# Closing weights split three blocks into the context half's last group, a second bank for odd tiles, and an ending in written-out order with GpSimd weighing five products

**Profiler page.** How to read it: one execution, slowest core, us unless ns; L and a number is a source line. 1 busy time by engine, 2 the same in 40 slices (tenths; PEclk the granted TensorE clock), 3 DMA queues, 4 the chain that set the end, 5 groups by cost and what they waited for, 6 DMA issues and landing times. The chain is left out here.

```text
span 1006.4 us, 19300 instructions
## 1 busy us (share of the span) xinstructions
PE 940.8 (93%) x6934; PEld 885.3 (88%) x6934; DVE 742.5 (74%) x1704; ACT 584.8 (58%) x1243; POOL 357.4 (36%) x512
## 2 busy tenths in 40 slices
PE   8999999899899999999999999999996999999864
PEld 8899998588899999997788999999996989999764
DVE  7678777577687888865566677776588489898874
ACT  6356666432477777762345766665575466666431
POOL 4515555508334443315632000000026345544461
PEclk9999999999999999999999999999998999999987
DMA  8200000111588888824212000001000000000000
GB/s 239 84 1 1 1 1 1 42 44 63 185 262 265 266 259 253 262 95 129 63 42 85 1 1 2 1 2 43 1 22 2 1 12 22 20 14 23 21 22 21
DMA packets 50949, 72.38 MB, mean 72 GB/s; under 512 B 5489, under 2 KB 33777, under 8 KB 50865
## 3 DMA queue, kind: packets, MB, share of 16 engines
q1 hardware_dynamic: 45152, 55.81, 18.1%
q0 software_dynamic: 5024, 14.42, 4.2%
q10 hardware_dynamic: 688, 1.05, 0.3%
HBM read 59.34 MB, written 11.93 MB: 71 GB/s over the span
## 5 line engine op out<-in xcount | busy, mean ns | idle before, releaser
L2118 PE MATMUL wide<-V_hi,pt 128*128 128x258 f32 x400 | 117.7, 294 | 5.4 <-DVE pt L2722 5.4
L2120 PE MATMUL wide<-V_hi,pt 128*128 128x258 f32 x400 | 114.8, 287 | 0.0
L2119 PE MATMUL wide<-V_lo,pt 128*128 128x256 f32 x400 | 114.3, 286 | 0.0
L2118 PEld LDWEIGHTS wide<-V_hi,pt 128*128 128x128 f32 x400 | 77.3, 193 | 6.0 <-DVE pt L2722 5.8
L2579 POOL TENSOR_SCALAR V_hi<-rows 128x256 fp32r<-128x256 f32 (+1 forms) x9 | 8.9, 984 | 202.8 <-PE bank L2120 202.0
L2119 PEld LDWEIGHTS wide<-V_lo,pt 128*128 128x128 f32 x400 | 77.9, 195 | 0.2
L2120 PEld LDWEIGHTS wide<-V_hi,pt 128*128 128x128 f32 x400 | 77.5, 194 | 0.0
L43 PE MATMUL bank<-rx_hi,expert_w_hi 128*128 128x256 f32 x256 | 73.6, 287 | 1.6 <-PEq L1100 1.6
L45 PE MATMUL bank<-rx_hi,expert_w_lo 128*128 128x256 f32 x256 | 71.5, 279 | 0.0
L44 PE MATMUL bank<-rx_lo,expert_w_hi 128*128 128x256 f32 x256 | 71.5, 279 | 0.0
L503 POOL DMA_INDIRECT rxr<-token_rows,lists x39 | 56.8, 1457 | 27.6 <-issue 14.9
(11 more groups left out here) (527 smaller groups left out, 3639.6 us busy)
## 6 DMA issues: line engine op xcount, KB each, us to landing
sraw<-w1T SPq DMA_DIRECT2D x14, 512.0 KB, 4.6
sraw<-w3T SPq DMA_DIRECT2D x14, 512.0 KB, 4.9
sraw<-w2T SPq DMA_DIRECT2D x14, 512.0 KB, 5.0
raw_even<-w1T SPq DMA_DIRECT2D x11, 512.0 KB, 4.4
raw_even<-w3T SPq DMA_DIRECT2D x11, 512.0 KB, 5.0
raw_even<-w2T SPq DMA_DIRECT2D x11, 512.0 KB, 5.0
routed_results<-rys POOLq DMA_DIRECT2D x15, 256.0 KB, 4.5
X<-x SPq DMA_DIRECT2D x4, 512.0 KB, 6.6
```

The costliest lines, as they stand in the source:

```text
L2118: pe.matmul(dst[:, 0:D + 2], hi[:, x], v_hi(k), start=opens(n) and j == 0, stop=False)
L2119: pe.matmul(dst[:, 0:D], hi[:, x], v_lo(k), start=False, stop=False)
L2120: m = pe.matmul(dst[:, 0:D + 2], lo[:, x], v_hi(k), start=False, stop=closes(n) and k == keys_of(n)[-1])
```

**Starting point.**

| what | us |
|---|---|
| time, median of 3 runs (lowest, highest) | 1010.18 (1009.96, 1013.87) |
| the profiled execution: time | 1008.3 |
| the profiled execution: span | 1006.4 |
| PE (TensorE matmul) busy | 940.8 (93%) |
| DVE (VectorE) busy | 742.5 (74%) |
| ACT (ScalarE) busy | 584.8 (58%) |
| POOL (GpSimd) busy | 357.4 (36%) |

**Computes.**

```python
def L1_xattn(char_emb, subword_emb, ...):       # 2048 tokens (layer-normed), 1601 context rows
    char2sub = softmax(Q_char @ K_sub.T * scale) @ V_sub     # tokens look at the context
    sub2char = softmax(Q_sub @ K_char.T * scale) @ V_char    # context rows look at the tokens
    sub2char = interp_linear(sub2char, L_char)               # 1601 rows -> 2048
    gate = sigmoid(concat(char2sub, sub2char) @ Wg.T + bg)
    return gate * char2sub + (1 - gate) * sub2char
def L1_ffn(x, gate_W, expert_W, out_W):         # x is layer-normed by the caller
    p = softmax(x @ gate_W.T)                   # 8 gates
    cnt = counts of (p > 0.3) as an index 0 or 1             # so experts 0 and 1 alone count
    scale = cnt * p
    return einsum(x @ expert_W, scale) @ out_W.T
x = x + L1_xattn(layernorm(x), ctx, ...)
x = x + L1_ffn(layernorm(x), ...)
```

**Modification.**

- The four closing weights (gate weights, two folded expert products, gate logits) are split into rounded part and remainder at blocks 7, 8 and 9 of the context half's last group and at block 1 of the token half; before, at blocks 2 to 5 of the token half. The second expert's weights now come last.
- Odd tiles are interpolated into another PSUM bank (`banks[2]`) and one block earlier. GpSimd builds its interpolation weights four tiles ahead, and inverts tile i-1's variance behind the mix of tile i.
- From the fourth-last block of the last group but one on, the loops stop, and every engine follows a list of its own. Tiles 13 to 15 get places of their own for their tokens, tile 15 its own gate input, tiles 11 to 15 two alternating places for the normed tile; tiles 14 and 15 have their second product in banks of its own.
- For tiles 9 to 13 GpSimd does the weighing and subtraction of the first expert product in two instructions; VectorE did it in one.

```diff
+                def second_bank(i):
+                    return weighted_bank[i - 14] if i >= 14 else xb(i)
+                def ib(i):
+                    return jb(i) if i % 2 == 0 or i >= 13 else banks[2]
+                LATE = [first[SG - 1] + 7, first[SG - 1] + 8, first[SG - 1] + 9, NSB + 1]
...
                     def interpolate(i):
-                        dst = jb(i)[:, 0:D]
+                        dst = ib(i)[:, 0:D]
...
-                        if b == 2 and real(v):
+                        if b == 1 and real(v):
                             interpolate(v)
...
-                    for n in range(NBLK):
+                    for n in range(END_AT):
                         b, u, v = post(n)
                         weighted(n)
...
-                    turn(LAST - 1)
-                    second_product(LAST - 3)
...
-                    first_products(LAST)
-                    second_product(LAST)
+                    turn(11)
+                    weighted(END_AT)
...
+                    weighted(END_AT + 9)
+                    weighted(END_AT + 10)
+                    interpolate(14)
+                    first_products(11)
+                    turn(14)
+                    second_product(10)
+                    interpolate(15)
+                    x_turn(12)
+                    turn(15)
+                    gate(14)
+                    second_product(11)
+                    first_products(12)
+                    gate(15)
+                    x_turn(13)
+                    second_product(12)
+                    first_products(13)
+                    x_turn(14)
+                    second_product(13)
+                    first_products(14)
+                    x_turn(15)
+                    first_products(15)
+                    second_product(14)
+                    second_product(15)
...
-                        if NSB + 2 <= n < NSB + 6:
+                        if n in LATE:
...
+                    def join_first(i):
+                        part, weight = first_product[:, i % 2, 0:D], sc3[:, i % 2, 0:1]
+                        pool.wait_ge(soft, 6 * i + 6)
+                        pool.tensor_scalar(part, part, weight, None, ALU.mult).then_inc(weighed, 1)
+                        pool.wait_ge(weighed, i - 8)
+                        pool.tensor_tensor(token(i), part, token(i), ALU.subtract).then_inc(joined, 1)
```

More of the change, by code:

```diff
@@ L1837, in cross_phase, with gin @@
                 mx, spread_out = rows[:, 0:512], [rows[:, 512:640], rows[:, 640:768], rows[:, 384:512]]
+                def gin(i):
+                    if i == LAST:
+                        return (pt[:, (END_AT + 8) % 3, k, :].rearrange("p (c n) -> p c n", n=P) for k in range(2))
+                    return gin_hi, gin_lo
                 def xt(i):
@@ L1855, in cross_phase @@
                 EW = raw[:, 2048:3072].rearrange("p (e n) -> p e n", e=2)
-                xn = raw[:, 0:D]
+                xn_of = [raw[:, 0:D], rows[:, 0:D]]
                 first_product = raw[:, D:3 * D + 2 * E].rearrange("p (k n) -> p k n", k=2)
@@ L1938, in cross_phase @@
                     ctx, "row_known tent_step tent_done rows_high rows_copied rows_split")
[L1939 to L1942, removed]
+                (between, copied, mixed, turned, in_high, in_low, gated, biased, squashed, scaled, moved, stat, gathered, inv, normal,
+                 x_turned, x_high, x_low, first_done, first_kept, soft_top, soft_less, soft, soft_exped, second_done, added, weighed, joined, out_done,
+                 stored) = sems(
+                    ctx, "between copied mixed turned in_high in_low gated biased squashed scaled moved stat gathered inv normal "
+                         "x_turned x_high x_low first_done first_kept soft_top soft_less soft soft_exped second_done added weighed joined out_done "
+                         "stored")
                 score_bank = [wide[:, 1024:1536], wide[:, 1536:2048]]
@@ L1947, in cross_phase @@
                 LAST = NT - 1
+                END_AT = first[NG - 1] - 4
                 def jb(i):
-                    return score_bank[0] if i == LAST else banks[0]
+                    return score_bank[i - 13] if 13 <= i < LAST else banks[0]
                 def xb(i):
-                    return score_bank[1] if i == LAST else banks[1 + i % 2]
+                    return mb if i == 14 else banks[1] if i == LAST else banks[1 + i % 2]
+                def second_bank(i):
+                    return weighted_bank[i - 14] if i >= 14 else xb(i)
+                def ib(i):
+                    return jb(i) if i % 2 == 0 or i >= 13 else banks[2]
                 UNITS = ([("k", b, h) for b in range(3) for h in range(DC)] + [("v", i, 0) for i in range(8)]
@@ L1996, in token_back @@
                     def token_back(i):
-                        sp.dma_start(token(i), kept[i * P:(i + 1) * P, :]).then_inc(x_back[i % 4], 16)
+                        sp.dma_start(token(i), kept[i * P:(i + 1) * P, :]).then_inc(x_back[i % 4 if i < 13 else i - 9], 16)
                     sp.wait_ge(low_done, first[SG - 1] + 3)
@@ L2013, in _ @@
                         sp.wait_ge(stored, 16 * (i + 1))
-                        if i + 4 < NT:
+                        if i <= 8:
                             token_back(i + 4)
+                        if i == 7:
+                            sp.wait_ge(low_done, first[NG - 2] + 1)
+                            for k in range(13, NT):
+                                token_back(k)
                 @blk.tensor
@@ L2143, in turn @@
                         pe.wait_ge(copied, i + 1)
+                        if 0 < i < 13:
+                            pe.wait_ge(biased, i)
                         for t, src in enumerate((c2s, inter)):
@@ L2160, in x_turn @@
                         pe.wait_ge(normal, i + 1)
-                        if i == 1:
-                            pe.wait_ge(finished, NC)
-                        elif 1 < i < LAST:
+                        if i % 2 and i < 11:
+                            pe.wait_ge(copied, i + 3)
+                        elif i == 14:
+                            pe.wait_ge(lowered, NBLK)
+                        elif i == LAST:
+                            pe.wait_ge(out_done, 13)
+                        elif 1 < i:
                             pe.wait_ge(out_done, i - 1)
                         for c in range(DC):
-                            m = pe.transpose(xb(i)[:, c * P:(c + 1) * P], xn[:, c * P:(c + 1) * P], ident[:, :])
+                            m = pe.transpose(xb(i)[:, c * P:(c + 1) * P], xn_of[i % 2 if i > 10 else 0][:, c * P:(c + 1) * P], ident[:, :])
                         m.then_inc(x_turned, 1)
@@ L2245, in _ @@
                                 spread_turn(g)
-                    turn(LAST - 1)
-                    second_product(LAST - 3)
[L2248 to L2258, removed]
-                    first_products(LAST)
-                    second_product(LAST)
+                    turn(11)
+                    weighted(END_AT)
+                    spread_turn(NG - 1)
+                    weighted(END_AT + 1)
+                    gate(11)
+                    weighted(END_AT + 2)
+                    x_turn(10)
+                    weighted(END_AT + 3)
+                    interpolate(12)
+                    first_products(9)
+                    interpolate(13)
+                    turn(12)
+                    first_products(10)
+                    weighted(END_AT + 4)
+                    turn(13)
+                    weighted(END_AT + 5)
+                    gate(12)
+                    weighted(END_AT + 6)
+                    second_product(9)
+                    weighted(END_AT + 7)
+                    gate(13)
+                    weighted(END_AT + 8)
+                    x_turn(11)
+                    weighted(END_AT + 9)
[21 more added lines that the diff above has]
+                    second_product(15)
                 @blk.scalar
@@ L2398, in copy @@
                             act.wait_ge(turned, i - 1)
-                        act.activation(inter[:, i % 2, :], jb(i)[:, 0:D], ACT.Copy).then_inc(copied, 1)
+                        act.activation(inter[:, i % 2, :], ib(i)[:, 0:D], ACT.Copy).then_inc(copied, 1)
                     def normalise(i):
                         act.wait_ge(inv, 3 * i + 3)
-                        if i:
+                        if i == 11:
+                            act.wait_ge(max_turned, NG)
+                        elif i > 11:
+                            act.wait_ge(x_turned, i - 1)
+                        elif i:
                             act.wait_ge(x_turned, i)
-                        act.activation(xn, token(i), ACT.Identity, bias=SHIFT[:, i:i + 1],
+                        act.activation(xn_of[i % 2 if i > 10 else 0], token(i), ACT.Identity, bias=SHIFT[:, i:i + 1],
                                        scale=RSTD[:, i:i + 1]).then_inc(normal, 1)
@@ L2444, in early_step @@
```

(203 more changed lines are left out.)

115 lines of the change are left out of this document (56 added, 59 removed).

**Outcome.** Run time went down by 3.0%.

The changed kernel takes 980.79 us (median of 4 runs, 979.74 to 981.41), the kernel before 1010.07 us (4 runs): ratio 0.9701, 95% interval 0.9676 to 0.9726, or 29.3 us less. Its profiled execution took 981.41 us with a span of 979.6 us.

A forecast was written before the change was run, and what follows sets the result against it. TensorE was taken to bound the token half until about 950 us, then the last tiles' closing chain. 1010 us less 10 us in the ending and 3 us at the seam gave 997 us, range 985 to 1009.

The forecast's parts named there:

- In the ending some 30 us are lost, 16 can be had, 10 are taken: Last 66.4 us: TensorE idle and lowered clock lose about 30 us; some 16 us recoverable, 10 us counted.
- The border at 950 us: Token half: TensorE bounds it until about 950 us, after that the closing chain of the last tiles does.
- Held-back products fill the waits: Ending: second products of tiles 10 and 11 and first of 11, after the last attention block, fill waits; within the 10 us.
- The tail is the last tiles passing one after the other: Ending: tiles 13 to 15 pass singly while TensorE waits for token split (8.7 us) and normed tile (5.8 us).
- Own banks and token places take away waits between tiles: Ending: separate banks and token places remove waits between tiles; no size of its own, within the 10 us.
- VectorE sheds five additions: Ending: VectorE is relieved of five additions of 0.49 us each, counted within the 10 us.
- The seam, where the token half begins, gives 3 us: Start of token half: moving weight splits away takes instructions such as a 1.31 us one off the chain; 3 us.
- In the middle nothing: Middle of the token half, where TensorE is nearly full: no gain expected.
- The rival, 1016 us, with the attention blocks starved by the lists: Last eleven attention blocks starve behind unready VectorE or ScalarE instructions, clock falls: about 1016 us; slower by over 0.5%: 0.10.

**Why the prediction was right in direction and wrong in size.**

The main cause: the order, in all engines' lists, of the last eleven attention blocks and of the closing steps around them. With the same places and the same work in the old order the kernel took 1000.2 us, in the new order 980.4 us. The other 9 to 11 us of the 29.3 us came from what the loops changed: the weight splits moved into the context half alone gave 1007.7 us against 1010.1 us, and the odd tiles' bank with the earlier interpolation brought that to 999.0 us.

The prediction said 997 us, 985 to 1009; measured were 980.8 us. Point by point:

- *In the ending some 30 us are lost, 16 can be had, 10 are taken.* This term of the sum failed most, by its size: counted from the start of the token half's last two groups, the ending shrank from 84.8 to 63.8 us, by 21.0 us. Two errors made it small. The estimate took the last tile's path from bias to last addition, about 14 us, wholly off the 30 us of loss, as what no order removes. Before, that path took 14.5 us (989.0 to 1003.6 us), but TensorE was busy with products in 6.4 us of it, so it wasn't all loss; in the changed kernel it took 12.2 us (964.4 to 976.7 us). And clock loss was in the 30 us but wasn't followed, and was put too low: each stretch's busy time was weighed with the stretch's mean clock, which gives 7 us (the 35.9 us of work at full clock add up to 35.8), while the matmuls lay where the clock was low, as from 982.9 to 988.5 us, 5.1 us busy, all of it at a clock of 0.50. By the stretches at that level, with some 18 us of busy time in them, an estimate is 9 us. With less idle time, the granted clock of the tail (all that lies behind the last attention block) went from 0.72 to 0.90, and that of the two groups' blocks ahead of it from 0.96 to 1.00. Idle time fell by 12.3 us, busy time for the same matmuls by 8.7 us. (The border at 950 us was wrong as well: the last attention block of before ended at 968.0 us, so 28.0 of the 66.4 us that were summed still had attention in them.)
- *Held-back products fill the waits.* Not so, as far as two of the three were tried: with tile 11's first and tile 10's second product ahead of the last two attention blocks the time is the same, 980.8 us. The stretch up to the last block is 2.7 us longer and the tail 3.1 us shorter.
- *The tail is the last tiles passing one after the other.* Right, and it is where the order works. In the old order TensorE's queue had tile 15's gate behind tile 13's products; the gate's input was there at 980.2 us, but TensorE stood until 982.9 us for tile 13's split, and VectorE then stood 6.2 us at tile 15's bias. In the new order the gates of tiles 14 and 15 have only tile 11's second and tile 12's first product between them, and TensorE doesn't wait there (958.5 to 963.8 us). Putting that gate, with its bias and tanh, behind tile 13's first product again cost 3.0 us. The Trainium skill, "Perfetto Trace Analysis", section "Tensor Engine Instruction (MATMUL, LD_WEIGHTS)", calls the queues of VectorE, ScalarE and GpSimd strict FIFO; the trace agrees, with tile 13's logits ready from 985.0 us on behind the bias that VectorE started at 989.0 us.
- *Own banks and token places take away waits between tiles.* By themselves they didn't: with all the new places and the old order the kernel took 1000.2 us, against 999.0 us without them. Whether the new order would work without them was not run.
- *VectorE sheds five additions.* Worth nothing: with VectorE weighing those products in the new order the kernel took 980.4 us. VectorE was then 96% busy in the last attention blocks (34.67 of 36.1 us), and they took no longer (36.0 us with GpSimd weighing). In the tail GpSimd's two instructions stand on the chain that ended last themselves (1.17 and 0.73 us for tile 12, ahead of tile 15's variance; start, us, what, in the chain of the changed kernel):

```profile
966.00 0.27 POOL SHIFT L2736
966.27 1.17 POOL sraw L2725
967.51 0.73 POOL X L2727
968.24 0.09 issue
968.33 0.23 POOL RSTD L2732
```

- *The seam, where the token half begins, gives 3 us.* Right: with the weight splits moved and nothing else the kernel gained 2.4 us (ratio 0.9979, 0.9968 to 0.9990), with TensorE's wait for the probabilities' remainder down from 4.1 to 1.9 us.
- *In the middle nothing.* Wrong, the second step that failed: 4.9 us in groups 3 to 6 of the token half's eight. TensorE looked full there (108.67 of 112.8 us busy), but in each of the four groups it waited once, for 1.0 us on average, for ScalarE's copy of the odd tile's interpolation; interpolating one block earlier, into a bank of its own and with GpSimd's weights ready sooner, removed all four. The prediction took "nearly full" for nothing to gain and put no price on the missing 4%.
- *The rival, 1016 us, with the attention blocks starved by the lists.* It didn't come: TensorE's idle time in the stretch of these blocks fell from 6.6 to 1.7 us.

What stays open: the last two token groups' 10 us and the tail's 11 us were not split exchange by exchange or engine by engine; one exchange (3.0 us) was shown, and one shift of two products (0 us). That the clock followed the idle time is read from the traces; no run kept the clock up by itself.

**What to carry to other kernels.**

In an ending with several tiles in flight, look for the instruction whose input is ready while its engine stands in front of another tile's: move the last tile's path ahead in every queue, and test that by one exchange. New buffers gained nothing by themselves, and a lighter VectorE gained nothing even in the new order. And in a stretch where TensorE is 96% busy, ask the waits view before writing off the rest: here four waits of the same kind were one misplaced step.

**What the runs showed of the hardware.**

GpSimd slows VectorE where the token half begins. Before the change, GpSimd's and VectorE's timelines:

```profile
755.22 2.66 POOL L2590 TENSOR_TENSOR CT_lo<-X,CT_hi 128x1024 fp32r<-128x1024 f32 x1
```

```profile
755.54 2.88 DVE L2722 TENSOR_TENSOR pt<-Fx,pt 128x512 fp32r<-128x512 f32 x1
...
785.87 0.68 DVE L2722 TENSOR_TENSOR pt<-Fx,pt 128x512 fp32r<-128x512 f32 x1
```

The same subtraction takes 0.68 us alone and 2.88 us when it starts while GpSimd is in a 2.66 us instruction; it ends 0.54 us after GpSimd's. The Trainium skill, "SBUF — State Buffer", section "Who interferes with whom", says that a VectorE instruction with two SBUF inputs contends with a GpSimd instruction that reads SBUF, and calls the port pair they share an exclusive lock; for this pair the trace agrees. Not every overlap costs that much: beside GpSimd's two smaller steps (761.31 us, 1.98 us together), VectorE's maximum of two tiles of 128x512 at 761.98 us took 0.69 us in the same trace.

The clock made a difference of 1.4 us between two single profiles. In the kernel with VectorE weighing in the new order, around 805 us:

```profile
790.00:804.70 14.70, 13.12 (x107) 12.53 (x106) 11.67 (x26) 9.47 (x24) 8.10 (x10) 1.00 0.01 2
804.70:808.10 3.40, 3.40 (x19) 3.40 (x18) 1.73 (x4) 1.44 (x3) 0.00 (x0) 0.51 0.00 0
808.10:820.00 11.90, 11.90 (x102) 11.90 (x102) 9.91 (x27) 7.54 (x19) 7.94 (x10) 1.00 0.05 15
```

TensorE is busy throughout the middle row, but at 1.2 GHz; the idle time, 1.6 us, lies in the row before it. Token groups 3 to 6 took 109.3 us in that execution and 107.9 us in the changed kernel's, though they are the same code, so a difference of this size between two profiles need not be the effect of an edit.
